# One block from the first cross attention to the second, causal lots ordered by token half, and the causal merge split into halves

**Profiler page.** How to read it: one execution, slowest core, us unless ns; L and a number is a source line. 1 busy time by engine, 2 the same in 40 slices (tenths; PEclk the granted TensorE clock), 3 DMA queues, 4 the chain that set the end, 5 groups by cost and what they waited for, 6 DMA issues and landing times. The chain is left out here.

```text
span 736.0 us, 14623 instructions
## 1 busy us (share of the span) xinstructions
PE 638.8 (87%) x5596; PEld 473.3 (64%) x5596; DVE 574.1 (78%) x1198; ACT 452.4 (61%) x732; POOL 316.7 (43%) x403
## 2 busy tenths in 40 slices
PE   2676999999999686699999879899999897699993
PEld 1375778999989542233333257789999796377773
DVE  5876599999999565888885156999999974978886
ACT  1625579887876271246667616698878762456761
POOL 2581456555568630221112314565688895500001
PEclk9968899999999898999999978999999996799998
DMA  7200000000006001000000002200010002000001
GB/s 241 86 1 1 2 1 1 2 2 1 2 30 201 1 23 35 0 1 1 1 1 1 1 0 67 78 2 1 2 30 2 1 2 61 0 2 1 2 2 29
DMA packets 11197, 16.95 MB, mean 23 GB/s; under 512 B 1516, under 2 KB 8824, under 8 KB 10872
## 3 DMA queue, kind: packets, MB, share of 16 engines
q1 hardware_dynamic: 10984, 16.02, 7.3%
q10 hardware_dynamic: 144, 0.01, 0.0%
HBM read 10.26 MB, written 0.52 MB: 15 GB/s over the span
## 5 line engine op out<-in xcount | busy, mean ns | idle before, releaser
L850 ACT ACTIVATE BIG<-BIG,PBIAS 128x512 f32<-128x512 f32 x208 | 142.2, 709 | 35.5 <-DVE BIG L921 35.2
L881 DVE TENSOR_TENSOR RM<-PS,RM 128x512 f32<-128x512 f32 x192 | 127.9, 678 | 13.6 <-ACT BIG L858 10.0
L858 ACT ACTIVATE BIG<-PS 128x512 f32<-128x512 f32 x208 | 120.6, 583 | 23.4 <-PE PS L784 16.7
L921 DVE TENSOR_TENSOR BIG<-BIG,PS 128x512 f32<-128x512 f32 x200 | 131.4, 677 | 0.0
L766 POOL TENSOR_TENSOR BIG<-BIG 128x512 f16<-128x512 f32 x96 | 111.9, 1165 | 7.7
L782 PE MATMUL PS<-QH,CT 128*128 128x256 f16 (+1 forms) x408 | 112.1, 275 | 1.7 <-PEq L644 1.0
L783 PE MATMUL PS<-QL,CT 128*128 128x256 f16 (+1 forms) x408 | 112.0, 274 | 0.0
L784 PE MATMUL PS<-QH,CT 128*128 128x256 f16 (+1 forms) x408 | 112.0, 274 | 0.0
L812 PE MATMUL PS<-VN,BIG 128*128 128x129 f32 x832 | 111.7, 277 | 0.0
L1533 ACT ACTIVATE BIG<-PS 128x1024 f32<-128x1024 f32 (+3 forms) x96 | 73.3, 812 | 62.2 <-PE PS L1478 62.1
L1567 DVE TENSOR_REDUCE MXC<-PS 128x4 f32<-128x512 f32 x144 | 90.5, 686 | 25.5 <-PE PS L1466 25.1
(11 more groups left out here) (283 smaller groups left out, 1287.7 us busy)
## 6 DMA issues: line engine op xcount, KB each, us to landing
BIG<-BIG SPq DMA_DIRECT2D x2, 2048.0 KB, 8.6
VN<-in_ctx SPq DMA_DIRECT2D x1, 3200.0 KB
NAT<-in_L_ffn_W SPq DMA_DIRECT2D x6, 256.0 KB, 3.1
XT<-in_L_ffn_W SPq DMA_DIRECT2D x6, 256.0 KB, 3.4
BIG<-BIG SPq DMA_DIRECT2D x32, 32.0 KB, 1.9
BIG<-in_L_ffn_W SPq DMA_DIRECT2D x4, 256.0 KB, 3.6
SQUARES<-in_squares SPq DMA_DIRECT2D x1, 960.0 KB, 4.8
ROWS_ALL<-in_rows SPq DMA_DIRECT2D x1, 576.0 KB, 6.2
```

What stands on the lines that cost most here:

```text
L850: act.activation(slot(b), slot(b), ACT.Exp, bias=PBIAS[0:rows_of(chunk(b)[1]), :]).then_inc(s_pr, 1)
L858: act.activation(slot(b), score_bank(b), ACT.Copy).then_inc(s_scc, 1)
L881: dve.tensor_tensor(r, score_bank(b), r, ALU.max).then_inc(s_ring, 1)
L921: dve.tensor_tensor(s2, s2, m.unsqueeze(1).broadcast_to([P, 2, QW]), ALU.subtract).then_inc(s_sub, 1)
```

**Timings so far.**

| what | before |
|---|---|
| median of three runs, us | 737.15 |
| profiled execution, us; its span, us | 737.93; 736.0 |
| mean granted TensorE clock | 0.943 |
| busy TensorE / VectorE / ScalarE / GpSimd | 87% / 78% / 61% / 43% |
| row maxima of the causal attention (VectorE) | 144 reductions, 686 ns each |
| first causal row maximum (VectorE), starts at | 289.35 us |
| last kept causal mix (ScalarE), starts at | 422.67 us |

**Reference program.**

```python
# layer 0: local attention, then cross attention 1, then a Fourier mixing layer
q = comb_feat @ Wq + bq; k = img_feat @ Wk + bk; v = img_feat @ Wv + bv
x = softmax(q @ k.T) @ v
out = layernorm(comb_feat + x) * gamma + beta
...
# layer 1: causal self attention with 16 heads of 8, then cross attention 2 on the
# same context (query = x @ W + b, key = ctx @ W + b, value = ctx), then 8 experts, top 2
```

**Modification.** The blocks of the first cross attention, the stage between, the causal attention, the merge, the normalisation, the queries and the second cross attention become one block, in which each engine runs its parts in a row. The causal lots go over the first 512 tokens for all heads and then over the last 512. The keys' copies have a semaphore for each lot, and eight of the 16 units are projected among the first causal items. The merge into queries is made for each half of the tokens: the first half between the steps of the last causal lot, the second in the first 27 steps of the second cross attention. Early expert weights are loaded after the second half's queries, and GpSimd splits one expert ahead of the attention in place of three.

```diff
-        def attend(finish, meanwhile=None, loads=None, between=None, alongside=None):
-
-
-            n = xc["n"]
+        def attention(finish, meanwhile=None, between=None, alongside=None, before_scores=None, queries_at=None):
...
+                    if b == 0 and before_scores is not None:
+                        before_scores(pe)
+                    if j == 0 and queries_at is not None and c in queries_at:
+                        pe.wait_ge(s_qh, queries_at[c])
+                        pe.wait_ge(s_ql, queries_at[c])
...
-        AT = [work(2048, TOKENS), work(3072, TOKENS), work(12288, TOKENS), OT[:, :]]
+        AT = [SQUARES[:, 1:9, :].rearrange("p k d -> p (k d)"), SQUARES[:, 9:17, :].rearrange("p k d -> p (k d)"),
+              NAT[:, :, :].rearrange("p t d -> p (t d)"), OT[:, :]]
+        QF2 = AT[0]
...
-        UNIT_BANK = [(5, 6, 7, 3, 4)[n % 5] for n in range(len(UNITS))]
+        UNIT_BANK = [5, 6, 7, 3, 4, 5, 6, 7, 3, 0, 1, 2, 3, 0, 1, 2]
...
+        def project_rows(pe, n):
+            g, side, h = UNITS[n]
+            before = [m for m in range(n) if UNIT_BANK[m] == UNIT_BANK[n]]
+            if before:
+                pe.wait_ge(s_cl, before[-1] + 1)
+            pe.wait_ge(s_gk, TURN_ORDER.index((3, 2 * h + 1)) + 1)
+            if UNIT_BANK[n] in (3, 4):
+                pe.wait_ge(s_gx, 2)
+            if UNIT_BANK[n] in (1, 2):
+                pe.wait_ge(s_gx, QUARTERS)
+            pe.matmul(unit(n)[1], HEAD_ROWS[:, side, g * P:(g + 1) * P], XT[:, h * HALF:(h + 1) * HALF],
+                      start=True, stop=True).then_inc(s_cp, 1)
...
+            turn(pe, 3, 3)
+            project_rows(pe, 7)
...
+        def keys_apart(sp):
+            sp.wait_ge(s_ckz, 16)
+            for n, (g, side, h) in enumerate(UNITS):
+                if side == 1:
+                    half = slice(h * HALF, (h + 1) * HALF)
+                    sp.wait_ge(s_cl, n + 1)
+                    for i in range(HPG):
+                        own = slice(STRIP * i, STRIP * (i + 1))
+                        sp.dma_start(KZ[own, g * HPG + i, half], KS[own, g, half]).then_inc(s_ckd[g][h], 16)
...
-        SHORT_AT_END = 2
-        LOT = ([(g, 0) for g in range(GROUPS - SHORT_AT_END)] + [(g, 1) for g in range(GROUPS)]
-               + [(g, 0) for g in range(GROUPS - SHORT_AT_END, GROUPS)])
+        LOT = [(g, h) for h in range(2) for g in range(GROUPS)]
...
+        FINAL = START2[LOTS - 1]
+        RSTD_STEP = 4
+        UNITS_BEHIND = {1: (8,), 2: (9,), 4: (10,), 5: (11,), 9: (12, 13), 10: (14, 15)}
+        VALUES_BEHIND = (0, 7)
+        LOWS_BEFORE = {4: (8,), 5: (9,), 7: (10,), 8: (11,), 10: (12,), 11: (13, 14, 15)}
...
-        BANK = [((4, 5, 7, 0, 1, 2, 3)[j % 7] if j < AHEAD else (4, 5, 7)[j % 3]) for j in range(len(ITEMS))]
+        BANK = [(4, 5, 7)[j % 3] for j in range(len(ITEMS))]
...
+                if k == 0 and t == half * HT:
+                    pe.wait_ge(s_cl, UNITS.index((g, 0, half)) + 1)
+                    for m in range(half + 1):
+                        pe.wait_ge(s_ckd[g][m], 16 * HPG)
...
+            for j in range(AHEAD):
+                pass1(j)
+                for n in UNITS_BEHIND.get(j, ()):
+                    project_rows(pe, n)
+                if j in VALUES_BEHIND:
+                    project_values(pe, VALUES_BEHIND.index(j))
+            pe.wait_ge(s_cl, len(UNITS))
+            pe.wait_ge(s_cv, 2)
+            for n in range(N2):
+                lot, k = STEPS2[n]
+                if k == 0:
+                    pe.wait_ge(s_c1m, ITEMS.index(("turn", lot)) + 1)
+                mine = WITH_STEP[n]
+                scores(n, 0)
+                for j in mine[:len(mine) // 2]:
...
+                scores(n, 1)
+                for j in mine[len(mine) // 2:]:
+                    pass1(j)
+                if n >= 2:
+                    values(n - 2)
+                if n >= FINAL - 1:
+                    merge_first_half(pe, n - FINAL)
+            values(N2 - 2)
+            values(N2 - 1)
...
+                for n in LOWS_BEFORE.get(j, ()):
+                    head_rows_low(dve, n)
...
+        def merge_turn(pe, t):
+            h = t // HT
+            b = HEADS_BANK[h][t % 2]
+            pe.wait_ge(s_c2a, GROUPS * (h + 1))
+            if t % HT >= 2:
+                pe.wait_ge(s_ca, t - 1)
+            elif h == 1:
+                pe.wait_ge(s_cbs, 2)
+            for g in range(GROUPS):
+                mm = pe.transpose(PS[:, b, g * P:(g + 1) * P], AT[g][:, t * P:(t + 1) * P], ident[:, :])
+            mm.then_inc(s_ct1, 1)
...
+        def merge_first_half(pe, step):
+            if step == -1:
+                pe.wait_ge(s_c1m, len(ITEMS))
+                merge_turn(pe, 0)
+                merge_turn(pe, 1)
+            if step == 0:
+                merge_turn(pe, 2)
+                merge_turn(pe, 3)
+            if step == 1:
+                merge_turn_back(pe, 0)
+            if step == 2:
+                merge_project(pe, 0)
+            if step == 5:
+                merge_turn_norm(pe, 0)
+            if step == 6:
+                merge_query(pe, 0)
+            if step == 7:
+                merge_fold(pe, 0)
...
+        def merge_first_half_dve(dve):
+            for t in half_tiles(0):
+                merge_divide(dve, t)
+            dve.wait_ge(s_ct2, 1)
+            dve.tensor_copy(ANT[:, half_of(0)], PS[:, BACK_BANK[0], :]).then_inc(s_ca2, 1)
+            merge_add(dve, 0)
+            merge_statistics(dve, 0)
+            dve.wait_ge(s_grs, len(STATS_ORDER) + 1)
+            for t in half_tiles(0):
+                done = dve.tensor_scalar(XN[:, t, :], X[:, t, :], MV[:, t, 0:1], RS[:, t:t + 1], ALU.subtract, ALU.mult)
+            done.then_inc(s_ga, 1)
+            dve.wait_ge(s_gt, len(TURN_ORDER) + 1)
+            dve.tensor_copy(XT[:, half_of(0)], PS[:, NORM_BANK[0], :]).then_inc(s_gk, 1)
+            dve.wait_ge(s_q, 3)
+            dve.tensor_scalar(QF2[:, half_of(0)], PS[:, QUERY_BANK[0], :], C["L1_xattn_b"][:, 0:1], None,
+                              ALU.add).then_inc(s_qs, 1)
+            dve.wait_ge(s_qf, 3)
+            dve.tensor_copy(QH[:, half_of(0)], PS[:, FOLD_BANK[0], :]).then_inc(s_qh, 1)
+            merge_query_rest(dve, 0)
...
+        def merge_second_half_pe(pe, t):
+            if t in (2, 6):
+                merge_turn(pe, HT + (t - 2) // 2)
+                merge_turn(pe, HT + (t - 2) // 2 + 1)
+            if t == 10:
+                merge_turn_back(pe, 1)
+            if t == 13:
+                merge_project(pe, 1)
+            if t == 19:
+                merge_turn_norm(pe, 1)
+            if t == 22:
+                merge_query(pe, 1)
+            if t == 25:
+                merge_fold(pe, 1)
+
+        def merge_second_half_dve(dve, t):
+            if t in (2, 6):
+                merge_divide(dve, HT + (t - 2) // 2)
+                merge_divide(dve, HT + (t - 2) // 2 + 1)
+            if t == 13:
+                merge_add(dve, 1)
+                merge_statistics(dve, 1)
+            if t == 26:
+                merge_query_rest(dve, 1)
+
+        def merge_second_half_act(act, t):
+            if t == 10:
+                act.wait_ge(s_ct2, 2)
+                act.activation(ANT[:, half_of(1)], PS[:, BACK_BANK[1], :], ACT.Copy).then_inc(s_ca2, 1)
+            if t == 16:
+                act.wait_ge(s_gnm, len(APPLY_ORDER) + 1)
+                for m in half_tiles(1):
+                    done = act.activation(XN[:, m, :], X[:, m, :], ACT.Identity, bias=NM[:, m:m + 1], scale=RS[:, m:m + 1])
+                done.then_inc(s_ga, 1)
+            if t == 19:
+                act.wait_ge(s_gt, len(TURN_ORDER) + 2)
+                act.activation(XT[:, half_of(1)], PS[:, NORM_BANK[1], :], ACT.Copy).then_inc(s_gk, 1)
+            if t == 22:
+                act.wait_ge(s_q, 4)
+                act.activation(QF2[:, half_of(1)], PS[:, QUERY_BANK[1], :], ACT.Identity,
+                               bias=C["L1_xattn_b"][:, 0:1]).then_inc(s_qs, 1)
...
-        EARLY_EXPERTS, FIRST_EXPERTS = 6, 3
+        EARLY_EXPERTS, FIRST_EXPERTS = 6, 1
...
-            m = b // 2 - LAG // 2
+            m = b // 2 - 2
...
+            sp.wait_ge(s_ql, 4)
+            sp.wait_ge(s_cbs, 3)
...
+            merge_rstd(pool, 1)
...
-        norm_stage(X, XN, 1e-5)
-        query_stage(W["w1x_t"][:, :], C["L1_xattn_b"][:, 0:1], W["L1_xattn_W"][:, :], C["L1_xattn_b"][:, 0:1])
-        attend(add_out, early_experts_split, early_experts_loaded, experts_between)
+        def causal_banks_read(pe):
+            pe.wait_ge(s_c2e, 2 * N2)
+
+        first = attention(keep_out, add_biases, alongside=(first_norm_pe, first_norm_act, first_norm_dve, first_norm_pool))
+        second = attention(add_out, early_experts_split, experts_between,
+                           alongside=(merge_second_half_pe, merge_second_half_act, merge_second_half_dve, None),
```

(311 more changed lines are left out.)

803 lines of the change are left out of this document (283 added, 520 removed).

**Forecast.** It took two idle stretches, with VectorE and TensorE sharing the limit between them, as the bound. 737 - 1 - 12 + 5 - 3 = 726 us, a little less with block ends, so 725; range 712 to 737 us.

**After the run.** The edit saved 3.4% of the run time.

The kernel takes 711.84 us, the median of four runs (710.53 to 713.14), against 737.85 us for the kernel before in the same series; the ratio is 0.966, with a 95% interval of 0.963 to 0.969. In a later series the same kernel took 709.61 us against 738.16, ratio 0.962 (0.958 to 0.966). The profiled execution has a span of 711.4 us, 24.6 us less than before, at a mean granted clock of 0.957.

What follows compares the result with a forecast made beforehand.

Steps and rivals of the forecast that it cites:

- the joint stretch: Last addition of maxima to second attention's first score: first half's merge between the last lot's steps, 25 us for 37, saving 12.
- the charge in the filling: Second half's merge, moved into the busy first steps of the second cross attention, was to cost 5 us there.
- the early start: Ahead of the first row maximum: causal lots start after their own half's units, gaining 6 us of idle time.
- The eight lows: Among the causal row maxima: VectorE work of 8 x 0.69 = 5.5 us, leaving about 1 us of the start's 6.
- the stretch of the maxima: First maximum to last addition, 120 us: VectorE nearly the limit, 99 us of reductions, so added lows cost 5.5 us.
- less throttling: At the start of the stretch where the second attention fills: a higher clock was to give back 3 us.
- the block ends: Block ends that fall out in the change were to save a little more, taking 726 us to 725.
- The way to slower: VectorE alone on the path early, TensorE stalled each step, late expert loads holding GpSimd: 20 us lost, 745 us; chance 0.10.

**Why the prediction was right in kind and half the size.**

**The cause.** The kernel became 26.0 us faster in the medians (737.85 to 711.84 us) and 24.6 us in the profiled spans, for two reasons of like size. Three events of the traces mark them: the first row maximum of the causal attention, the last addition of maxima to its queries, and the first score of the second cross attention. First, the causal attention starts sooner: its first row maximum is at 275.0 and not 289.4 us. Putting all units, value projections and key copies back ahead of it took the kernel to 725.7 us, a ratio of 0.981 to the kernel before in place of 0.966. Second, the merge into queries is done under other work: from the last addition to the first score it takes 26.1 us and not 37.4, and 4.3 of these 11.3 us are paid back behind the first score. With only the first half's merge put behind the last lot the kernel took 726.7 us, with only the second half's put ahead of the second attention 724.1 us.

The order of the lots gives nothing alone: the kernel before with only that changed took 0.998 of the time. Against that kernel, which has the new order too, the kernel after starts its maxima 15.9 us sooner and needs 4.1 us more for them, 11.8 us net; and it is 18.9 us shorter from the last addition to the first score and 4.6 us longer behind it, 14.3 us net. By the program the halves need the order, since a half's merge waits for all heads of its tokens; no run has the halves without it.

**Right in the sum, and in part by luck: the joint stretch.** The forecast took 25 us for the last lot with the first half's merge in it, 12 less than before; it takes 26.1. It was said as a chain of 25 us, an estimate that was not worked out from rows, and the parts are otherwise: steps of 20.8 us, which the merge between them lengthens by 5.3. Left behind the steps the chain takes 18.9 us.

**Right: the charge in the filling.** 5 us were charged for the second half's merge in the first steps of the second attention, and 4.4 were measured: from the first score to the end of the span it takes 293.75 us with it, and 289.35 with the half taken out and put ahead. The run without it starts the attention at a granted clock of 0.50 and not 1.00; a run that starts at 0.50 with the half in the filling took 296.3 us there, so with equal clocks the charge may be up to 7 us. The run without the half also loads the early expert weights 0.4 us behind the first score and not 26.6 us, but TensorE waits 2.1 us for GpSimd's splits in either.

**Wrong: the early start, forecast at 6 us less 5.5.** This term was far too small. The forecast counted VectorE's idle time ahead of the first maximum, 6 us, as the gain. The eight lows (VectorE's work on the low parts of the eight units that are projected later) it counted only as a cost among the maxima, 5.5 us. But lows that move behind the first maximum also leave the stretch ahead of it, with the TensorE products and ScalarE copies that feed them. The start came 14.3 us sooner. Two runs split it: with all units first but copies awaited by lot, the first maximum comes at 283.6 us, and with all copies awaited at 290.0, so the wait is worth 6.4 us, as forecast. The place of the units is worth another 9.9 us there (283.6 against 273.8 in the kernel after, in the same series), of which the longer stretch of maxima takes 3.3 back (116.3 against 113.0 us). The lows cost less than their 5.5 us there because a part of them fits into VectorE's idle time. From the first maximum to the end of the last addition, with all units first and copies by lot, and below it in the kernel after of the same series (columns: length, then busy us of TensorE, its weight loads, VectorE, ScalarE and GpSimd, then the granted clock and the DMA's share and rate):

```profile
283.63:397.36 113.73, 103.59 (x639) 34.85 (x643) 96.01 (x161) 61.38 (x82) 23.64 (x58) 0.96 0.01 3
```

```profile
273.77:390.80 117.03, 108.95 (x677) 38.92 (x675) 101.08 (x169) 67.72 (x92) 23.73 (x58) 1.00 0.02 6
```

VectorE works 5.1 us more and the stretch is 3.3 us longer: its idle time falls from 17.7 to 15.9 us. The clock is higher in the second, so a part of this may be the clock's.

**Wrong: the stretch of the maxima.** The forecast let the time from the first maximum to the last addition grow by the lows, 5.5 us; it shrank by 3.3 (119.8 to 116.5). What it left out is the order of the lots. With the two short lots at the end, the plan spreads their few row products thinly over the long steps before them, and VectorE works only 6.29 us of the ten from 390 in the kernel before:

```profile
390.00:400.00 10.00, 10.00 (x68) 3.18 (x64) 6.29 (x11) 8.86 (x10) 1.01 (x5) 1.00 0.00 0
```

In the kernel before with nothing but the lots' order changed this stretch took 112.4 us, 7.4 less, and VectorE's idle time in it fell from 23.9 to 17.2 us. The long lot that then stands behind gave 7.7 us back in that run; the forecast's 25 us for the joint stretch held this price already, so in its sum the order was paid for and not credited.

**Sum.** The forecast was 725 us, 12 under the kernel before. Its terms were 6 us for the start less 5.5 for the lows, 12 for the joint stretch less 5 in the filling, 3 for less throttling and 1 for the block ends, 11.5 us together; the spans differ by 24.6. The start was 8.3 us too small (14.3 against 6) and the stretch of the maxima 8.8 (3.3 shorter against 5.5 longer); the errors of the joint stretch and the filling, 0.7 each, cancel. The 4 us for throttling and block ends appear in no stretch beside these, and no run shows either: with the start put back in the single block, the first maximum came at 289.98 us, no sooner than before. 8.3 + 8.8 - 4 is the 13.1 us by which the forecast fell short. The stated range, 712 to 737 us, reaches the measured time only at its low end.

**The way to slower did not happen.** The forecast feared VectorE alone on the path early, the half chain stalling TensorE at each step, and late expert loads holding GpSimd, 20 us in all. The first would have been the stretch of maxima growing; it shrank. The second came in part, the 5.3 us by which the merge lengthens the steps, and hides 13.6. The loads do come late, and GpSimd waits 13.8 us for the first, but it has nothing else to do. ScalarE ends the first probabilities that GpSimd has to split at 453.88, and GpSimd begins 0.06 us later (timelines of ScalarE and GpSimd after):

```profile
447.88 1.04 POOL L1856 TENSOR_TENSOR NAT<-NAT,FACTORS 128x512 f32<-128x512 f32 x1 [13.83 <-DMA NAT<-in_L_ffn_W]
...
453.16 0.72 ACT L848 ACTIVATE BIG<-BIG,PBIAS 128x512 f32<-128x512 f32 x1
...
453.94 0.61 POOL L759 CAST BIG<-BIG 128x512 f16<-128x512 f32 x1 [0.19 <-ACT BIG L848]
```

Before the change the wait for all key copies hung on one semaphore for all of them. The Trainium skill, "DMA: Bandwidth & Descriptors", section "Why a DMA increments its semaphore by 16 and not by 1", says that a shared count does not tell which of several transfers in flight has landed, and asks for one semaphore for each slot in flight. The change gives each lot its own; no run here tests the rule itself, and what waiting by lot is worth is the 6.4 us at the first maximum.

**What to carry to other kernels.**

When work moves from ahead of a stage into the stage, count it twice: it leaves the way to the start, with all that feeds it, and it costs in the stage only what does not fit into the limiting engine's idle time there (9.9 us gained and 3.3 paid here). Mark the two or three events at which every order of work must pass, and read each kernel by the stretches between them; then an order that gives in one stretch and takes in the next (7.4 and 7.7 us) shows at once.

Half of a serial chain is not half of its time. From the last keep of the causal mix to the first score, merge, normalisation and query of all tokens took 23.9 us in the kernel before; for one half of the tokens they took 18.9 us (first half) and 20.1 us (second half) when put there alone. So here the split paid in full only with both halves hidden, and one half exposed leaves little or nothing of the gain: from the last addition to the end of the span it takes 319.9 us with both hidden, 336.0 with only the first half exposed, 335.5 with only the second, and 334.2 in the kernel before with the new order alone, which hides neither (the last three in executions 3.2, 4.5 and 2.1 us above their medians). For the same reason parts undone one at a time need not add up: here they cost about 13, 11 and 11 us, more than the 25 us that all gave together.

**What the runs showed of the hardware.**

A chain of merge and query that runs alone is slowed by the clock as well. With the first half's merge put behind the last lot, TensorE worked only 1.12 of the five us from 420, at a mean granted clock of 0.70, and in the next five the clock stood at 0.50, its 1.2 GHz level; there the pair of 128x512 products of the query took 2.08 us. Between the steps of the causal lot, at a clock of 1.00, the same pair took 1.12 us (timeline of TensorE after, and the window around it):

```profile
412.87 1.12 PE L1695 MATMUL PS<-XT,SQUARES 128*128 128x512 f32 x2
...
414.93 1.13 PE L1699 MATMUL PS<-SQUARES 128*128 128x512 f32 x2
```

```profile
410.00:415.00 5.00, 5.00 (x39) 1.78 (x33) 1.44 (x2) 2.78 (x6) 1.48 (x4) 1.00 0.00 0
```

So the two pairs of products take 1.9 us less when the chain is hidden. The Trainium skill, "TensorE: Matmul & The Clock Gate", section "What's actually happening", describes the slow clock as the resting state which activity lifts; these rows agree. What a low clock costs in the stretch of the row maxima no pair of runs here separates: the two that differ least otherwise, the wait for all copies or by lot, have mean granted clocks of 0.95 and 0.96 over it, and take 113.4 and 113.0 us.
